# A last confirmation left to SyncE, three decayed chunks of keys instead of four, and two reordered splits in a linear-attention and mixture-of-experts layer

## The chip, the cores and the metric

The kernel runs on one core of one Trainium2 chip. The metric is the device time of one execution in microseconds (us); the median of several executions is compared. Each core has TensorE (PE in the rows), VectorE (DVE), ScalarE (ACT), GpSimd (POOL) and SyncE (SP), which run their own instruction queues and wait for each other through semaphores, and 16 DMA engines. The profile also shows when a sequencer (PEq, POOLq, SPq and so on) executes an instruction that its engine does not count as busy, among them a drain.

## What is computed

A layer over 4 x 1024 tokens of 512 values. The normalised input goes through a linear attention with 16 heads that decay per head, and through a mixture of 8 experts, of which each token takes its best two; both results are added to the input.

```python
x = L0_attn_x
xn = _layernorm(x, axis=-1)
x = x + _L0_attn_ref(xn, ...) + _L0_ffn_ref(xn, ...)

# attention, by chunks of 128 tokens: one state per head, carried from chunk to chunk
scores = jnp.einsum('bchd,bshd->bhcs', qb, kb) * D[None]
o_intra = jnp.einsum('bhcs,bshd->bchd', scores, vb)
o_inter = jnp.einsum('bchd,bhde->bche', qb, S) * q_decay[None, :, :, None]
S_new = chunk_decay[None, :, None, None] * S + jnp.einsum('bshd,bshe->bhde', kb * k_decay[None, :, :, None], vb)

# the gate, a norm per head, the output weights
o = group_rmsnorm_fused_gate(o, gate, norm_w, H)
return jnp.einsum('bnd,de->bne', o, Wo)

# experts: capacity 1280 slots each
dispatched = xr[dispatch_mask.reshape(-1) % S].reshape(E, C, d)
h = jax.nn.relu(jnp.einsum('ecd,edf->ecf', dispatched, w1))
expert_out = jnp.einsum('ecf,efd->ecd', h, w2)
out = jnp.einsum('ks,ksm->sm', combine_weights, rerouted)
```

The state after the last chunk of a sequence (`S_final`) is not part of the result. A sequence of 1024 tokens has eight chunks.

## The kernel before

Every product of single-precision matrices is made as three fast products of a high and a low part. ScalarE writes the high part (a rounded copy), VectorE the low part (value minus high part). A "split" below is such a pair, and `..._low` its half on VectorE.

**Attention.** The 32 tiles of 128 tokens are taken in 8 groups (`SUPERS`, index `g`) of 4 chunks (`TPG`); two groups make a sequence, so in odd groups the fourth chunk is the last of its sequence. In a group the heads are taken in 4 sets (`GROUPS`, index `i`). One pair of them is a unit, `u = 4 g + i`, 32 in all. In each unit TensorE makes in this order: the scores (`score`), the turned decayed keys (`turn_kd`, four transposes of 128 x 128 into `t_bank`), the gate (`project_gate`), the next unit's q, the updates of the state (`update_states`), the next unit's k, and the outputs (`attend`). GpSimd makes the decayed keys `kdT` (`decayed_k`, line 515) and queries; ScalarE copies the turned keys out (line 772); VectorE masks the scores (line 905) and runs the chain of states (`states`, lines 966 to 975). In odd groups `update_states` and `states` take three chunks already, while `decayed_k`, `turn_kd` and ScalarE's copy take all four.

In the second set of a group (`i == 1`) the outputs of the group before are projected: `project_out` makes four tiles into the banks `proj[0]` and `proj[1]` in turn, VectorE adds the input to each (`add_residual`, line 1003) in one of the two buffers `y_attn`, and SyncE stores each to the result. The third and fourth tile need the buffers of the first and second again, so they wait for those stores (`y_stored`). `project_gate` of the next unit writes `proj[1]`, so TensorE waits for all four (`y_ready`, line 1392).

**The passage to the experts** are units 29 to 31 and what follows. In unit 29 VectorE also makes the first four low parts of expert weights (`split_low`, line 1008) and reads two flags from memory (line 261). The first expert's first four blocks of 128 tokens are gathered into `y` by GpSimd (line 575), turned by TensorE (`turn_first`, line 1361), written as high part by ScalarE (`first_high`) and as low part by VectorE (`first_low`, line 1019). Block 3 uses the bank of block 0, so `turn_first(3)` waits for `first_low(0)` (`xT_lo_made`, line 1450). The first product of the experts waits for all four low parts, and `finish_out`, the last part of the attention's output, for `oT_low(31)`.

**Experts.** Each has 1280 slots in blocks of 4, 1, 1 and 4 tiles. GpSimd gathers the tokens (line 613) and adds each finished tile to the result by a scattered, adding DMA (`scatter`, line 626). `confirm` (line 629) then waits on GpSimd until those DMAs have landed and counts up `adds_over`, for which ScalarE, VectorE wait before they write `y` again. At the kernel's end SyncE waits for all stores and adds too (lines 457 to 460). Behind its last instruction each engine has a drain and then a barrier with all others (line 82 in the rows).

Nothing orders the work but the order in which it is written down for each engine, and the semaphores.

Of the kernel before, what the change touches and what calls it, by code (L numbers as in the profile page):

```python
# [70 lines left out]
def build(nc, x, log_decay, wq, wk, wv, wo, wg1, wg2, norm_w, w_route, w1, w2, out):  # L71
# [10 lines left out]
    with ExitStack() as ctx:  # L82
# [254 lines left out]
        def decay_cols(table_row):  # L337

            return table_row.unsqueeze(1).to_broadcast([P, TPG, P])

        def by_chunk(ap):
            return ap.rearrange("p (c s) -> p c s", c=TPG)

# [119 lines left out]
        def _(pool):  # L463
# [47 lines left out]
            def decayed_k(u):  # L511
                pool.wait_ge(S["k_ready"], u + 1)
                pool.wait_ge(S["decay_made"], 1)
                wait(pool, ("kd_turned", u))
                g_.tensor_tensor(by_chunk(kdT[:, :]), by_chunk(kT[:, :]), decay_cols(k_decay[:, u % GROUPS, :]),
                                 ALU.mult).then_inc(S["kdT_ready"], 1)

            def decayed_q(u):
                pool.wait_ge(S["q_ready"], u + 1)
# [123 lines left out]
            for e in range(EXPERTS):  # L643
                for j in range(1, LAST + 1):
                    gather(e, j)
                pool.wait_ge(S["add_rows_ready"], e + 1)
                for j in range(LAST):
                    scatter(e, j)
                    if j < LAST - 1:
                        confirm(e, j)  # L650
                if e < EXPERTS - 1:
                    pool.wait_ge(S["gather_rows_ready"], e + 2)
                    gather(e + 1, 0, (0, 1))
                confirm(e, LAST - 1)
                if e < EXPERTS - 1:
                    gather(e + 1, 0, (2, 3))
                scatter(e, LAST)
                confirm(e, LAST)

        @block.scalar  # L660
        def _(act):
# [107 lines left out]
            for u in range(ATTN_UNITS):  # L769
                g, i = u // GROUPS, u % GROUPS  # L770
                act.wait_ge(S["kd_turned"], u + 1)
                a.copy(kd[:, :, :], by_chunk(t_bank[:, :])).then_inc(S["kd_ready"], 1)
                act.wait_ge(S["gate_projected"], u + 1)
                wait(act, ("gated_ready", u))
                a.activation(tanh_g[:, :], proj[1][:, :], ACT.Tanh, scale=0.5).then_inc(S["tanh_ready"], 1)
                if u > 0:
                    square(u - 1)
                if u < ATTN_UNITS - 1:
                    silu_q(u + 1)
                    if u == ATTN_UNITS - 2:  # L780
                        for n in range(FPC, UNITS):
                            split_high(0, n)
                    silu_k(u + 1)
                if i == 2 and g < SUPERS - 1:
                    for j in range(TPG):
                        xnT_high(TPG * (g + 1) + j)
                if 1 < u < ATTN_UNITS - 1:
                    oT_high(u - 2)
                if i == GROUPS - 1 and g < SUPERS - 1:
                    gate_high(g + 1)  # L790
                    for j in range(TPG):
                        silu_v(TPG * (g + 1) + j)
                if u == ATTN_UNITS - GROUPS:
                    for n in range(FPC):
                        split_high(0, n)
# [52 lines left out]
        def _(dve):  # L848
# [109 lines left out]
            def states(u):  # L958

                g, i = u // GROUPS, u % GROUPS  # L960
                n = TPG if g % 2 == 0 else TPG - 1
                decay = chunk_decay[:, i:i + 1]
                dve.wait_ge(S["updated"], u + 1)
                dve.wait_ge(S["decay_made"], 1)
# [123 lines left out]
            for u in range(ATTN_UNITS):  # L1088
# [12 lines left out]
                if i == 2 and g < SUPERS - 1:  # L1101
                    for j in range(TPG):
                        xnT_low(TPG * (g + 1) + j)
                elif u > 1:
                    oT_low(u - 2)
                gate_output(u)
                if i == 2 and g < SUPERS - 1:
                    oT_low(u - 2)
# [2 lines left out]
                if i == 1 and g > 0:  # L1111
                    add_residual(TPG * (g - 1), proj[0])
                    if g < SUPERS - 1:
                        norm_pair(2 * (g + 1) + 1)
                    else:
                        for n in range(FPC):
                            split_low(0, n)
                    for j in range(1, TPG):
                        add_residual(TPG * (g - 1) + j, proj[j % 2])
                    if g < SUPERS - 1:  # L1120
                        normalise(TPG * (g + 1) + 2)
                        normalise(TPG * (g + 1) + 3)
                    else:
                        first_used = spares_of(dve, 0)
# [17 lines left out]
            turn_back(ATTN_UNITS - 2)  # L1142
            mean_square(ATTN_UNITS - 1)
            oT_low(ATTN_UNITS - 2)
            for i in range(BLOCKS[0] - 1):
                first_low(i)
            split_low(0, FPC)
            split_low(0, FPC + 1)
# [62 lines left out]
        def _(pe):  # L1211
# [91 lines left out]
            def turn_kd(u):  # L1303
                pe.wait_ge(S["kdT_ready"], u + 1)
                wait(pe, ("states_ready", u))
                turn(t_bank, kdT, TPG).then_inc(S["kd_turned"], 1)

            def project_gate(u):
                cols = slice(u % GROUPS * P, (u % GROUPS + 1) * P)
# [2 lines left out]
            def update_states(u):  # L1312
                g, i = u // GROUPS, u % GROUPS
                pe.wait_ge(S["kd_ready"], u + 1)
                pe.wait_ge(S["v_ready"], TPG * (g + 1))
                for c in range(TPG if g % 2 == 0 else TPG - 1):
                    last = mm(t_bank[:, c * P:(c + 1) * P], kd[:, c, :], v[:, c, i * P:(i + 1) * P], start=True, stop=True)  # L1317
                last.then_inc(S["updated"], 1)

# [251 lines left out]
```

## Time and profile before

| | |
|---|---|
| median of three runs | 2036.2 us (2036.11 to 2036.49) |
| profiled execution, its own time | 2036.99 us |
| its span, first to last instruction | 2035.3 us |
| TensorE busy | 2006.2 us (99%), 11064 matmuls |
| VectorE busy | 903.8 us (44%) |
| ScalarE busy | 553.1 us (27%) |
| GpSimd busy | 733.5 us (36%) |
| DMA, mean over the span | 74 GB/s |

The attention with the passage lies between 0 and about 555 us of the span, the experts behind it. In the 40 slices of the page TensorE shows 9 tenths or more everywhere but in the first and the last (7 each). So the places to look at are the few at which TensorE stands still, the span before its first and behind its last matmul, and the number of its instructions.

### The profile page before, as it was taken

The numbers are of one execution on the slowest core, as the hardware profiler recorded it, in microseconds if no ns is written. First come the engines' busy times: TensorE is split into PE (matmuls) and PEld (weight loads), VectorE is DVE, ScalarE is ACT, GpSimd is POOL, SyncE is SP. The second block draws the span as 40 slices with busy tenths as digits, with TensorE's granted clock in tenths as the row PEclk, the third lists the DMA queues.
The fourth block names the chain that finished last, engine by engine and source line by source line (L and its number), as shares of the span: only waits on it lengthen the run. The fifth ranks groups of instructions, "written<-read, shape, count | busy, mean of one in ns | idle before, by whom it ended". The sixth has DMA issues, their size and how long they took to land.

```text
span 2035.3 us, 27734 instructions
## 1 busy us (share of the span) xinstructions
PE 2006.2 (99%) x11064; PEld 1659.2 (82%) x11064; DVE 903.8 (44%) x1792; ACT 553.1 (27%) x986; POOL 733.5 (36%) x600
## 2 busy tenths in 40 slices
PE   7999999999999999999999999999999999999997
PEld 6888888888788888888888888888888888888886
DVE  7777777767752234334323422422342234324311
ACT  6322232223242123123212312421242123123211
POOL 4555544554442224323232431432142214223211
PEclk9999999999999999999999999999999999999999
DMA  7012021202352125214233421531162125224021
GB/s 236 30 64 85 32 75 63 85 28 79 103 163 38 42 51 153 40 60 114 64 68 70 130 45 52 127 67 31 47 156 42 37 48 159 38 62 110 28 32 21
DMA packets 85501, 151.37 MB, mean 74 GB/s; under 512 B 18304, under 2 KB 18304, under 8 KB 85360
## 3 DMA queue, kind: packets, MB, share of 16 engines
q1 hardware_dynamic: 61312, 105.64, 16.2%
q0 software_dynamic: 24048, 43.76, 12.1%
q8 instruction: 99, 1.62, 0.3%
q14 instruction: 42, 0.34, 0.1%
HBM read 109.82 MB, written 39.53 MB: 73 GB/s over the span
## 4 chain that ended last, share of the span: by engine, by line
PE 96%; DVE 1%; issue 1%; POOL 1%; DMA 1%; ACT 0%; DVEq 0%; SPq 0%; POOLq 0%
PE bank L1222 48%; PE bank L1486 34%; PE bank L1350 4%; PE bank L1229 2%; PE bank L1541 2%; PE bank L1276 1%; PE bank L1339 1%; PE bank L1317 1%; PE bank L1333 1%; PE bank L1250 1%; PE bank L1310 0%; DMA out_rows<-y_attn 0%; DVE scores L905 0%; POOL slot_table L559 0%; PE bank L1361 0%
## 5 line engine op out<-in xcount | busy, mean ns | idle before, releaser
L1169 DVE SCALAR_TENSOR_TENSOR h_lo<-bank,h_hi 128x512 fp32r<-128x512 f32 x254 | 175.4, 690 | 752.8 <-ACT h_hi L819 752.4
L613 POOL DMA_INDIRECT gathered<-xn_rows,gather_row x304 | 323.8, 1065 | 475.8 <-DVE x_blocks L1038 293.6
L1222 PE MATMUL bank<-xT_hi,w_hi 128*128 128x512 f32 x1024 | 398.7, 389 | 0.6 <-issue 0.6
L1222 PE MATMUL bank<-xT_lo,w_hi 128*128 128x512 f32 x1024 | 398.4, 389 | 0.0
L1222 PE MATMUL bank<-xT_hi,w_lo 128*128 128x512 f32 x1024 | 398.4, 389 | 0.0
L1486 PE MATMUL bank<-w_hi,h_hi 128*128 128x512 f32 x1016 | 395.2, 389 | 0.0
L1486 PE MATMUL bank<-w_lo,h_hi 128*128 128x512 f32 x1016 | 395.2, 389 | 0.0
L1486 PE MATMUL bank<-w_hi,h_lo 128*128 128x512 f32 x1016 | 395.2, 389 | 0.0
L819 ACT ACTIVATE h_hi<-bank 128x512 fp32r<-128x512 f32 x254 | 151.8, 597 | 806.2 <-PE bank L1222 806.0
L626 POOL DMA_INDIRECT out_rows<-y,add_row x80 | 128.9, 1611 | 543.8 <-ACT y L812 472.9
L1222 PEld LDWEIGHTS bank<-xT_hi,w_hi 128*128 128x128 f32 x1024 | 192.2, 188 | 41.9 <-issue 2.1
L1222 PEld LDWEIGHTS bank<-xT_hi,w_lo 128*128 128x128 f32 x1024 | 192.2, 188 | 39.9
L1222 PEld LDWEIGHTS bank<-xT_lo,w_hi 128*128 128x128 f32 x1024 | 192.3, 188 | 39.7
L1486 PEld LDWEIGHTS bank<-w_hi,h_lo 128*128 128x128 f32 x1016 | 190.7, 188 | 39.6
L1486 PEld LDWEIGHTS bank<-w_hi,h_hi 128*128 128x128 f32 x1016 | 190.8, 188 | 39.6
L1486 PEld LDWEIGHTS bank<-w_lo,h_hi 128*128 128x128 f32 x1016 | 190.7, 188 | 39.4
L1008 DVE TENSOR_TENSOR w_lo<-raw_weights,w_hi 128x512 fp32r<-128x512 f32 x256 | 167.6, 684 | 76.7 <-ACT w_hi L724 76.2
L724 ACT CAST w_hi<-raw_weights 128x512 fp32r<-128x512 f32 x256 | 149.8, 617 | 89.4 <-DMA raw_weights<-in_L_ffn_w 82.8
L567 POOL TENSOR_TENSOR head_scale<-mean_sq,minus_half 128x16 f32<-128x16 f32 x32 | 103.0, 3217 | 105.1 <-DVE mean_sq L912 104.9
L559 POOL DMA_INDIRECT slot_table<-record,slot_no x64 | 66.4, 1038 | 64.4 <-PE bank L1276 48.2
L905 DVE TENSOR_TENSOR scores<-bank,intra_decay 128x512 f32<-128x512 f32 x128 | 79.0, 677 | 14.1 <-PE bank L1276 13.1
L1043 DVE TENSOR_TENSOR xT_lo<-x_blocks,xT_hi 128x512 fp32r<-128x512 f32 x76 | 54.1, 712 | 57.6 <-ACT xT_hi L767 57.6
(203 smaller groups left out, 2355.3 us busy)
## 6 DMA issues: line engine op xcount, KB each, us to landing
raw_weights<-in_L_ffn_w SPq DMA_DIRECT2D x256, 256.0 KB, 11.8
x_in<-in_L_attn_x SPq DMA_DIRECT2D x32, 256.0 KB, 3.5
xn_rows<-xn SPq DMA_DIRECT2D x32, 256.0 KB, 2.5
x_res<-in_L_attn_x SPq DMA_DIRECT2D x32, 256.0 KB, 4.4
out_rows<-y_attn SPq DMA_DIRECT2D x28, 256.0 KB, 2.0
gathered<-xn_rows,gather_row POOLq DMA_INDIRECT x304
out_rows<-y,add_row POOLq DMA_INDIRECT x80, 5.0
attn_raw<-in_L_attn_Wq SPq DMA_DIRECT2D x4, 256.0 KB, 4.7
```

The source lines that it names most:

```text
L559: pool.indirect_dma_start(table[:, :], bass.IndirectOffsetOnAxis(ap=slot_no[:, t, i:i + 1], axis=0), record[:, t, i, :], None, bounds_chec ...
L567: g_.tensor_tensor(head_scale[:, u % 2, :], mean_sq[:, u % 2, :], minus_half[:, :], ALU.pow).then_inc(S["head_scale_ready"], 1)
L613: pool.indirect_dma_start(xg[:, nth % 2, q * P:(q + 1) * P], None, xn_pieces, bass.IndirectOffsetOnAxis(ap=gather_row[:, col, q:q + 1], ax ...
L626: pool.indirect_dma_start(out[:, :], bass.IndirectOffsetOnAxis(ap=add_row[:, col:col + 1], axis=0), y[:, i, :], None, compute_op=ALU.add). ...
L724: a.copy(unit_parts(u)[0], raw[:, u % UNITS, :]).then_inc(S["ffn_hi"], 1)
L819: a.activation(h_parts(e, j, f)[0][:, 0:n * P], h_bank[f % 2][:, 0:n * P], ACT.Relu).then_inc(S["h_hi_ready"], 1)
L905: v_.tensor_tensor(by_chunk(scores[:, r, :]), by_chunk(sc[r][:, :]), decay_cols(intra_decay[:, u % GROUPS * HPG + r, :]), ALU.mult).then_i ...
L1008: v_.tensor_tensor(lo, raw[:, u % UNITS, :], hi.bitcast(F32), ALU.subtract).then_inc(S["ffn_lo"], 1)
L1169: v_.scalar_tensor_tensor(lo[:, 0:n * P], h_bank[f % 2][:, 0:n * P], 0.0, hi[:, 0:n * P].bitcast(F32), ALU.max, ALU.subtract).then_inc(S[" ...
L1222: last = mm(dest, at(left[l], t), at_r(right[r], t), start=(i == 0), stop=(i == n - 1))
L1350: last = mm(bank[:, :], oT[l][:, t, part], (w_hi["o"], w_lo["o"])[r][:, t, :], start=(start and t == ks[0] and l == r == 0), stop=(stop an ...
L1486: last = mm(y_bank[i][:, :], hx[:, part], wx[c][:, f % FPC, :], start=(f == 0 and l == 0), stop=(f == FT - 1 and l == 2))
```

## The change

Four edits, in the files' own words:

```diff
+        def carried_chunks(u):
+
+            return TPG if u // GROUPS % 2 == 0 else TPG - 1
...
                 wait(pool, ("kd_turned", u))
-                g_.tensor_tensor(by_chunk(kdT[:, :]), by_chunk(kT[:, :]), decay_cols(k_decay[:, u % GROUPS, :]),
-                                 ALU.mult).then_inc(S["kdT_ready"], 1)
+                n = carried_chunks(u)
+                g_.tensor_tensor(by_chunk(kdT[:, :])[:, 0:n, :], by_chunk(kT[:, :])[:, 0:n, :],
+                                 k_decay[:, u % GROUPS, :].unsqueeze(1).to_broadcast([P, n, P]), ALU.mult).then_inc(S["kdT_ready"], 1)
...
                 scatter(e, LAST)
-                confirm(e, LAST)
+                if e < EXPERTS - 1:
+                    confirm(e, LAST)
...
-                a.copy(kd[:, :, :], by_chunk(t_bank[:, :])).then_inc(S["kd_ready"], 1)
+                n = carried_chunks(u)
+                a.copy(kd[:, 0:n, :], by_chunk(t_bank[:, :])[:, 0:n, :]).then_inc(S["kd_ready"], 1)
...
+                if u == ATTN_UNITS - 1:
+                    first_low(0)
                 gate_output(u)
...
                     add_residual(TPG * (g - 1), proj[0])
                     if g < SUPERS - 1:
                         norm_pair(2 * (g + 1) + 1)
-                    else:
+                    add_residual(TPG * (g - 1) + 1, proj[1])
+                    if g == SUPERS - 1:
                         for n in range(FPC):
                             split_low(0, n)
-                    for j in range(1, TPG):
-                        add_residual(TPG * (g - 1) + j, proj[j % 2])
+                    add_residual(TPG * (g - 1) + 2, proj[0])
+                    add_residual(TPG * (g - 1) + 3, proj[1])
...
             oT_low(ATTN_UNITS - 2)
-            for i in range(BLOCKS[0] - 1):
+            for i in range(1, BLOCKS[0] - 1):
                 first_low(i)
...
-                turn(t_bank, kdT, TPG).then_inc(S["kd_turned"], 1)
+                turn(t_bank, kdT, carried_chunks(u)).then_inc(S["kd_turned"], 1)
```

In the 16 units of odd groups GpSimd decays, TensorE turns and ScalarE copies three chunks instead of four. GpSimd no longer runs the last `confirm` (expert 7, last block); SyncE's waits at the end are as before. On VectorE two things change place: in unit 29 the second `add_residual` comes ahead of the four splits of weights, and in unit 31 `first_low(0)` comes ahead of `gate_output(31)`, out of the row behind it. The units of groups 0 to 6 keep their order.

VectorE in unit 29, before (`y_attn` is written by `add_residual`, `w_lo` by `split_low`, `first_row` are the first expert's token numbers):

```order
L983 STREAM_TRANSPOSE turned_odd<-gated 128x512
L1013 TENSOR_SCALAR first_row<-slot_rec 128x4
L1003 TENSOR_TENSOR y_attn<-bank,x_res 128x512
L1008 TENSOR_TENSOR w_lo<-raw_weights,w_hi 128x512 x4
L1003 TENSOR_TENSOR y_attn<-bank,x_res 128x512 x3
L261 TENSOR_LOAD spare_used
```

and now:

```order
L990 STREAM_TRANSPOSE turned_odd<-gated 128x512
L1020 TENSOR_SCALAR first_row<-slot_rec 128x4
L1010 TENSOR_TENSOR y_attn<-bank,x_res 128x512 x2
L1015 TENSOR_TENSOR w_lo<-raw_weights,w_hi 128x512 x4
L1010 TENSOR_TENSOR y_attn<-bank,x_res 128x512 x2
L261 TENSOR_LOAD spare_used
```

One addition has moved from behind the four splits to ahead of them.

VectorE in unit 31 and behind it, before (`xT_lo` is written by `first_low`, `gated` and `turned_odd` by `gate_output`, `squares` and `normed` belong to the norm per head):

```order
L997 TENSOR_TENSOR oT_lo<-normed,oT_hi 128x512
L981 SCALAR_TENSOR_TENSOR gated<-tanh_g,bank 128x512
L983 STREAM_TRANSPOSE turned_odd<-gated 128x512
L988 TENSOR_TENSOR squares<-turned_even,head_scale 128x512
L993 STREAM_TRANSPOSE normed<-squares 128x512
L911 TENSOR_REDUCE sum_sq<-squares 128x16
L912 TENSOR_SCALAR mean_sq<-sum_sq 128x16
L997 TENSOR_TENSOR oT_lo<-normed,oT_hi 128x512
L1019 TENSOR_TENSOR xT_lo<-bank,xT_hi 128x4x128 x3
L1008 TENSOR_TENSOR w_lo<-raw_weights,w_hi 128x512 x2
L1019 TENSOR_TENSOR xT_lo<-bank,xT_hi 128x4x128
```

and now:

```order
L1004 TENSOR_TENSOR oT_lo<-normed,oT_hi 128x512
L1026 TENSOR_TENSOR xT_lo<-bank,xT_hi 128x4x128
L988 SCALAR_TENSOR_TENSOR gated<-tanh_g,bank 128x512
L990 STREAM_TRANSPOSE turned_odd<-gated 128x512
L995 TENSOR_TENSOR squares<-turned_even,head_scale 128x512
L1000 STREAM_TRANSPOSE normed<-squares 128x512
L918 TENSOR_REDUCE sum_sq<-squares 128x16
L919 TENSOR_SCALAR mean_sq<-sum_sq 128x16
L1004 TENSOR_TENSOR oT_lo<-normed,oT_hi 128x512
L1026 TENSOR_TENSOR xT_lo<-bank,xT_hi 128x4x128 x2
L1015 TENSOR_TENSOR w_lo<-raw_weights,w_hi 128x512 x2
L1026 TENSOR_TENSOR xT_lo<-bank,xT_hi 128x4x128
```

One of the three low parts in a row has moved ahead of the gate.

## Rows read from the trace of the kernel before

**Rows 1.** Page, part 1: busy time, share, instructions of TensorE and its weight loads
```profile
PE 2006.2 (99%) x11064; PEld 1659.2 (82%) x11064; DVE 903.8 (44%) x1792; ACT 553.1 (27%) x986; POOL 733.5 (36%) x600
```

**Rows 2.** TensorE's waits, longest first: waiting line, awaited line, us in total, times, longest
```profile
PE bank L1229 <- DVE xn L872: 8.9, 1, 8.9
```

**Rows 3.** Timeline, TensorE, unit 29: start, us, line, operation, count, idle before
```profile
503.74 0.66 PE L1229 MATMUL bank<-ident,kdT 128*128 128x128 f32 x4
504.15 0.48 PE L1310 MATMUL bank<-g1T_parts,wg_parts 128*128 128x512 f32 x1
...
510.61 0.38 PE L1333 MATMUL bank<-qdT,carry 128*128 128x128 f32 x2
```

**Rows 4.** Timeline, VectorE: the last of unit 29's states
```profile
509.86 0.35 DVE L975 SCALAR_TENSOR_TENSOR state<-state,chunk_decay,update 128x128 f32<-128x128 f32 x1
```

**Rows 5.** Timeline, VectorE, behind unit 29: the splits, second and fourth residual
```profile
517.23 2.48 DVE L1008 TENSOR_TENSOR w_lo<-raw_weights,w_hi 128x512 fp32r<-128x512 f32 x4
519.63 0.68 DVE L1003 TENSOR_TENSOR y_attn<-bank,x_res 128x512 f32<-128x512 f32 x1
...
525.75 0.69 DVE L1003 TENSOR_TENSOR y_attn<-bank,x_res 128x512 f32<-128x512 f32 x1 [3.94 <-DMA out_rows<-y_attn]
```

**Rows 6.** Timeline, TensorE: last matmul of tiles 2 and 4; unit 30's gate
```profile
517.97 0.39 PE L1350 MATMUL bank<-wo_hi,oT_lo 128*128 128x512 f32 x1
...
523.41 0.39 PE L1350 MATMUL bank<-wo_hi,oT_lo 128*128 128x512 f32 x1
...
526.49 0.50 PE L1310 MATMUL bank<-g1T_parts,wg_parts 128*128 128x512 f32 x1 [1.00 <-DVE y_attn L1003]
```

**Rows 7.** Chain that ended last, start and us: the second residual's store
```profile
520.34 5.22 DMA out_rows<-y_attn
```

**Rows 8.** Page, part 6: DMA issues, count, KB each, median us from issue to landing
```profile
out_rows<-y_attn SPq DMA_DIRECT2D x28, 256.0 KB, 2.0
```

**Rows 9.** Timeline, VectorE, units 30 and 31: low part, masks, gate, last low part
```profile
534.33 1.55 DVE L997 TENSOR_TENSOR oT_lo<-normed,oT_hi 128x512 fp32r<-128x512 f32 x1 [0.69 <-ACT oT_hi L730]
...
537.14 2.45 DVE L905 TENSOR_TENSOR scores<-bank,intra_decay 128x512 f32<-128x512 f32 x4
...
545.34 0.69 DVE L981 SCALAR_TENSOR_TENSOR gated<-tanh_g,bank 128x512 f32<-128x512 f32 x1 [0.61 <-PE bank L1339]
...
552.39 0.68 DVE L1019 TENSOR_TENSOR xT_lo<-bank,xT_hi 128x512 fp32r<-128x512 f32 x1
```

**Rows 10.** Timeline, GpSimd: decayed keys of unit 31
```profile
534.05 1.27 POOL L515 TENSOR_TENSOR kdT<-kT,k_decay 128x512 f32<-128x512 f32 x1
```

**Rows 11.** Timeline, TensorE: around the turned first blocks, and the experts' first product
```profile
538.86 0.40 PE L1350 MATMUL bank<-wo_hi,oT_lo 128*128 128x512 f32 x1
539.64 2.83 PE L1361 MATMUL bank<-ident,y 128*32 128x128 f32 x96 [0.38 <-DVE scores L905]
...
548.53 0.39 PE L1350 MATMUL bank<-wo_hi,oT_lo 128*128 128x512 f32 x1
550.13 1.08 PE L1361 MATMUL bank<-ident,y 128*32 128x128 f32 x32 [1.21 <-DVE xT_lo L1019]
...
553.99 0.39 PE L1222 MATMUL bank<-xT_hi,w_hi 128*128 128x512 f32 x1
```

**Rows 12.** Line 82, sequencers' drains: ns min/median/max, first and last start
```profile
L82 PEldq DRAIN  x1: 4267/4267/4267, 2017.8 to 2017.8; - x1
...
L82 POOLq DRAIN  x1: 7173/7173/7173, 2027.9 to 2027.9; - x1
```

**Rows 13.** Line 634, the end of `confirm` on GpSimd's sequencer
```profile
L634 POOLq EVENT_SEMAPHORE  x32: 17/30/43, 654.8 to 2027.8; - x32
```

**Rows 14.** Chain that ended last: its last piece, the last adding scatter
```profile
2023.07 1.56 POOL out_rows L626
```

**Rows 15.** Timeline, GpSimd, unit 29: an indirect DMA and what follows it
```profile
510.23 0.97 POOL L559 DMA_INDIRECT slot_table<-record,slot_no  x1 [0.30 <-issue]
511.23 2.94 POOL L567 TENSOR_TENSOR head_scale<-mean_sq,minus_half 128x16 f32<-128x16 f32 x1
```

More of the change, by code:

```diff
@@ L960, in states @@
                 g, i = u // GROUPS, u % GROUPS
-                n = TPG if g % 2 == 0 else TPG - 1
+                n = carried_chunks(u)
                 decay = chunk_decay[:, i:i + 1]
@@ L1315, in update_states @@
                 pe.wait_ge(S["v_ready"], TPG * (g + 1))
-                for c in range(TPG if g % 2 == 0 else TPG - 1):
+                for c in range(carried_chunks(u)):
                     last = mm(t_bank[:, c * P:(c + 1) * P], kd[:, c, :], v[:, c, i * P:(i + 1) * P], start=True, stop=True)
```

## The prediction

> **What bounds the kernel now.** I read the page first: TensorE is busy for 2006.2 of 2035.3 us [rows 1], so only three things can shorten the span: fewer TensorE instructions, the moments at which TensorE stands still, and what lies behind its last matmul. The list of TensorE's waits comes next. The largest, 8.9 us, is the start, where the first tokens are normalised [rows 2]; the change does not touch it. All waits behind the first 60 us are three, in the passage to the experts: 1.00 us ahead of unit 30's gate, for the residual additions [rows 6]; 0.38 ahead of `turn_first`, for unit 31's masks; and 1.21 ahead of `turn_first(3)`, for `first_low(0)` [rows 11]. The reader is to see that each ends with VectorE, and that idle time counts from a matmul's modelled end. What is lost is more, start to start: matmuls follow each other every 0.23 us here (24 from 517.97 to 523.41 [rows 6]), so TensorE could have gone on at 538.86 + 0.23 = 539.09 and 548.53 + 0.23 = 548.76, and went on at 539.64 and 550.13: 0.55 and 1.37 lost, 0.16 more each than the waits say. Last I read the end. The last matmul's result is scattered by GpSimd from 2023.07 on, until 2024.63 [rows 14], its confirmation passes at 2027.8 [rows 13], and then GpSimd's drain starts, at 2027.9, and takes 7.17 us [rows 12]. That drain is what the span ends with: 2027.9 + 7.2 = 2035.1 of 2035.3.
>
> **Three chunks in odd groups.** Unit 29's four transposes start at 503.74, and the gate behind them starts at 504.15 [rows 3]: 0.41 us for four, 0.10 each. TensorE has no wait in units 4 to 29, so a transpose that goes shortens the span, unless something else becomes late. Nearest is the chain of states: in unit 29 its last step ends at 509.86 + 0.35 = 510.21, and `attend` starts at 510.61 [rows 3, 4]. That is 0.40 us of cover, and a unit that is shorter by 0.10 uses a quarter of it. With the cover gone the 0.10 would be worth nothing there. Units 4 to 7, 12 to 15, 20 to 23, 28 and 29 are 14: 14 x 0.103 = 1.4 us. Units 30 and 31 stand in the next term. GpSimd's `kdT` of 1.27 us [rows 10] should fall by a quarter, 0.3 us, ScalarE's copy likewise by at most a quarter of its time; neither is on TensorE's path in these units, where the queries' product lies between, so I cost them at nothing. Bounds: 0 (all cover gone) to 1.6 (all 16 turns).
>
> **The second residual ahead of four splits.** Before, four splits (2.48 us) hold the second addition until 519.63 [rows 5]. Its product's last matmul starts at 517.97 [rows 6] and lasts 0.39, so the addition can start at 518.4 and its store be issued at 519.1 instead of 520.34. That store took 5.22 us [rows 7], where the median of its kind is 2.0 [rows 8]; first gathers were under way beside it, and still are. It lands at 521.1 to 524.3. The fourth addition waited for it until 525.75 [rows 5]; its other condition, the fourth product, is met at 523.41 + 0.39 = 523.8. So it starts at 523.8 to 524.3, 1.4 to 1.9 us earlier. The splits now end near 521.6, and the third addition stands behind them, 0.5 us later than its product's end; nothing but the fourth addition waits behind it on VectorE, and this has time until 523.8. The weights' next loads are issued behind the last residual on SyncE's queue, so the later splits hold no load.
>
> TensorE's wait at the gate goes: 1.00 us, and 0.16 by the modelled end, 1.2. Unit 30's own turn is 0.1 shorter. From there VectorE's path to unit 31's masks decides when `turn_first` starts: `oT_low(28)` at 534.33 took 1.55 us [rows 9] beside GpSimd's `kdT`, which ran from 534.05 to 535.32 [rows 10]; other halves of this shape take 0.68 [rows 9]. With `kdT` 0.3 shorter it ends sooner. 1.2 + 0.1 + 0.3 = 1.6, and another 0.1 from unit 31's turn and the tight start of unit 30's `attend`: I take 1.7 us up to the start of `turn_first`. Bounds: 1.2 (only the gate's wait) and 2.1 (1.2 + 0.2 + 0.55 with the masks' wait gone too, + 0.1).
>
> **`first_low(0)` ahead of `gate_output(31)`.** VectorE stood idle for 0.61 us before that gate at 545.34 [rows 9], and a `first_low` takes 0.68 [rows 9], with starts about 0.6 apart in a row, as four splits of this shape in 2.48 us show [rows 5]. So it costs at most 0.1 there, and `turn_first(3)` no longer waits: 1.37 us. What is late next is `first_low(3)`. It ran from 552.39 to 553.07 [rows 9]; the experts' first product started at 553.99 [rows 11], and would now start at 552.62. As one `first_low` has left the row ahead of it, it ends near 552.5. That fits by 0.1, so I take 1.3. If it stayed at 553.07, 0.9 would be left: the lower bound.
>
> **The last confirmation.** GpSimd reaches its drain at the end of its last scatter, 2024.63, instead of 2027.9: 3.2 us. SyncE waits for the same adds as before, until about 2027.8, and then only for the barrier. What the drain does is not shown. Two rows speak for work of its own that moves with its start: it starts when all adds have landed and still takes 7.17 us [rows 12, 13], and in the middle of the kernel GpSimd goes on with other work 0.03 us after an indirect DMA (510.23 + 0.97 to 511.23 [rows 15]), so no 7 us of such an instruction are left over behind it. Against it stands TensorE's drain, 4.27 us from 2017.8 [rows 12], which covers its matmuls still in flight: a drain can contain waiting. Bounds: 0 (its time counts from the landing) to 4.8 (its 7.17 us count from the last issue at 2023.07 and hold the scatter: 2030.2 instead of 2035.1). I take 3.2, nearest to the row that starts with nothing in flight.
>
> The Trainium skill (Perfetto Trace Analysis, Sequencer-only Instruction (DRAIN, etc)) says that the profiler reports of such an instruction only its execution, and not the wait for semaphores ahead of it. By that rule GpSimd's 7.17 us are all the drain's own, and the sum stands at 7.6; TensorE's row shows that execution may still include what the engine has in flight, and by a drain that waits for the adds to land the sum would be 4.4.
>
> **Sum**, against the profiled execution: 1.4 + 1.7 + 1.3 + 3.2 = 7.6 us, from 2036.99 (span 2035.3) to 2029.4. The median of the runs stands at 2036.2, 0.8 below this execution, so the forecast is 2036.2 - 7.6 = **2028.6 us**.
>
> **Rivals.**
> 1. *The drain does not move* (the last edit does nothing): the drain waits for the adds, or its length counts from their landing. For it: TensorE's drain; against it: the rest of 7 us behind all landings. 2028.6 + 3.2 = 2031.8.
> 2. *The passage gains half*: the second store is held by the gathers as long as before and lands behind 524.3, or the wait of 1.37 turns into one for `first_low(3)` or `oT_low(31)`. For it: the 5.22 us of that store, and covers of 0.1; against it: the median of 2.0 and the idle VectorE ahead of the gate. 3.0 becomes 1.5: 2030.1.
> 3. *Slower than before: the drain is paid more than once.* The change lets it start while the last two adds are in flight. If it takes its 7.17 us for each add that it finds open, besides its own, it ends at 2024.63 + 3 x 7.17 = 2046.1 instead of 2035.1: 11.0 more, less 4.4 of the other edits, 2042.8. The mechanism decides the sign from 1.3 further lengths on: the drain has to end 4.4 us later than before, at 2039.5, to cancel the rest. One further length gives 2039.0 and a time just below before. Against it: no row shows a drain that depends on a number of transfers.
> 4. *The drain counts from the last issue*: 1.6 us more, 2027.0.
>
> **How the numbers follow.** The forecast has 0.57 (2027.7 to 2029.4), rival 1 has 0.20 (2031.0 to 2032.4), rival 2 0.13 (2029.4 to 2031.0), rival 3 0.04, rival 4 0.04, and 0.02 are left for what I have not seen. From 2027.0 to 2032.0 lie the forecast, rival 2, most of rival 1 and half of rival 4, about 0.87. A measurement of this kernel can tell some 0.2% from no change, 4.1 us: 2032.1 is the bound. Forecast, rivals 2 and 4 and nearly all of rival 1 lie below it: faster 0.89. Same 0.07, from rival 1 together with 2 and from one further drain. Slower 0.04, rival 3.
>
> **What would show it.** In the profile of the changed kernel: 112 transposes of `kdT` instead of 128, and no wait of TensorE in units 4 to 29; at unit 30's gate no wait, the fourth residual released by TensorE and not by a store; no wait at `turn_first(3)`, and at most 0.2 us at the experts' first product; at `turn_first` a rest of the wait for masks; GpSimd's drain starting at its last scatter's end, about 3 us ahead of SyncE's last wait, with the same 7.2 us. A drain longer by as much as it starts earlier is rival 1; waits that reappear at 550 to 556 us are rival 2; a drain over 10 us is rival 3. The prediction is wrong as a whole if a new wait of TensorE stands in the 14 units, or if the experts' part, which I take as unchanged, becomes longer.

## The result, and the profile after

The changed kernel takes 2030.11 us (median of 9 runs, 2029.56 to 2031.33), the kernel before beside it 2036.73 us (9 runs, 2034.13 to 2037.76). The ratio is 0.9969, with a 95% interval from 0.9960 to 0.9978: 6.3 us less, between 4.5 and 8.1. The forecast was 2028.6 us, 7.6 less; 7.6 lies inside that interval, so the runs alone do not show it to be too large. The two profiled executions stand at 2036.99 and 2029.56 us, with spans of 2035.3 and 2027.8.

The page of the changed kernel, part 1, the answer to [rows 1]:

```profile
PE 2003.6 (99%) x11048; PEld 1656.6 (82%) x11048; DVE 899.4 (44%) x1792; ACT 550.3 (27%) x986; POOL 723.9 (36%) x600
```

Sixteen transposes have gone from TensorE. Its waits in the changed kernel, in the columns of [rows 2] (waiting line, awaited line, us in total, times, longest):

```profile
PE bank L1239 <- DVE xn L879: 9.0, 1, 9.0
PE bank L1232 <- DVE wq_lo L898: 2.9, 1, 2.9
PE bank L1239 <- POOL kdT L520: 1.1, 1, 1.1
PE bank L1232 <- issue: 0.6, 2, 0.3
PE bank L1496 <- DVE h_lo L1179: 0.3, 1, 0.3
PE bank L1371 <- DVE scores L912: 0.2, 1, 0.2
```

The first four belong to the kernel's first microseconds, or are shares of a microsecond of issue. Of the three waits in the passage [rows 6, 11] only the one for masks is left (`scores`, 0.2). One line is new: 0.3 us in the experts, for `h_lo`, the low part of an activation on VectorE.

Timeline of VectorE behind unit 29 in the changed kernel, the answer to [rows 5]: start, us, operation, idle before and its releaser.

```profile
516.25 0.69 DVE L1010 TENSOR_TENSOR y_attn<-bank,x_res 128x512 f32<-128x512 f32 x1 [1.58 <-PE bank L1360]
516.86 2.49 DVE L1015 TENSOR_TENSOR w_lo<-raw_weights,w_hi 128x512 fp32r<-128x512 f32 x4
519.27 0.69 DVE L1010 TENSOR_TENSOR y_attn<-bank,x_res 128x512 f32<-128x512 f32 x1
521.69 0.69 DVE L1010 TENSOR_TENSOR y_attn<-bank,x_res 128x512 f32<-128x512 f32 x1 [1.74 <-PE bank L1360]
```

The second residual now stands ahead of the four splits, and the fourth is released by TensorE's product, no longer by a store. Further on, GpSimd's keys of unit 31, VectorE around `gate_output(31)`, and TensorE at unit 30's gate, `turn_first` and the experts' first product, answering [rows 6, 9, 10, 11]:

```profile
530.35 1.00 POOL L520 TENSOR_TENSOR kdT<-kT,k_decay 128x384 f32<-128x384 f32 x1 [0.35 <-ACT kT L708]
```

```profile
540.68 0.68 DVE L1026 TENSOR_TENSOR xT_lo<-bank,xT_hi 128x512 fp32r<-128x512 f32 x1
541.36 0.69 DVE L988 SCALAR_TENSOR_TENSOR gated<-tanh_g,bank 128x512 f32<-128x512 f32 x1
...
547.81 0.69 DVE L1026 TENSOR_TENSOR xT_lo<-bank,xT_hi 128x512 fp32r<-128x512 f32 x1
```

```profile
522.99 0.47 PE L1320 MATMUL bank<-g1T_parts,wg_parts 128*128 128x512 f32 x1
...
535.67 2.83 PE L1371 MATMUL bank<-ident,y 128*32 128x128 f32 x96 [0.25 <-DVE scores L912]
...
548.49 0.39 PE L1360 MATMUL bank<-wo_hi,oT_lo 128*128 128x512 f32 x1
548.71 0.40 PE L1232 MATMUL bank<-xT_hi,w_hi 128*128 128x512 f32 x1
```

`first_low(0)` runs ahead of the gate without pushing it off its operands, the last `first_low` starts at 547.81, and the experts' first product follows the matmul before it by 0.22 us, the usual distance, without a wait. It starts at 548.71 instead of 553.99 [rows 11].

The end: the sequencers' drains of line 82 (ns min/median/max, first and last start), answering [rows 12], and the last two pieces of the chain that ended last:

```profile
L82 PEldq DRAIN  x1: 4267/4267/4267, 2013.6 to 2013.6; - x1
...
L82 POOLq DRAIN  x1: 8975/8975/8975, 2018.6 to 2018.6; - x1
```

```profile
2017.67 0.94 issue
2018.61 1.79 POOLq L82
```

GpSimd's drain row now begins 0.23 us ahead of the last scatter, which runs from 2018.85 to 2020.41. The first 1.79 us of its 8.98 pass until that scatter has ended; the other 7.18 are as long as the 7.17 of before, and they end the span.

Matching every matmul of the two traces gives the shift along the program (changed minus before, us):

| stretch | forecast | measured |
|---|---|---|
| the first 60 us | 0 | -0.78 |
| three chunks, 14 units | -1.4 | -1.35 |
| second residual (with the turns of units 30 and 31), up to `turn_first` | -1.7 | -1.79 |
| `first_low(0)` | -1.3 | -1.31 |
| the experts, from the first product to the last | 0 | +1.05 |
| behind the last matmul | -3.2 | -3.22 |
| span | -7.6 | -7.4 |

In this pair of executions the four terms stand within 0.1 us each. Two things are left to explain: the 1.05 us that the experts give back, and why the medians show about 1 us less than the pair does. The first row is no effect of the change: in the other profiles of this document the first 60 us come out up to 1.6 us longer or 0.7 shorter than in the changed kernel's, and 0.7 shorter for the same program run again.

### The profile page after: what moved, and what is told of

It is laid out like the page before. It is cut to its first block, busy times and chain, and to the rows that moved or that the text cites. A ratio compares the mean times of both kernels' runs of the same rounds, so it can differ in the third digit from the quotient of the medians.

```text
span 2027.8 us, 27700 instructions
## 1 busy us (share of the span) xinstructions
PE 2003.6 (99%) x11048; PEld 1656.6 (82%) x11048; DVE 899.4 (44%) x1792; ACT 550.3 (27%) x986; POOL 723.9 (36%) x600
## 4 chain that ended last, share of the span: by engine, by line
PE 97%; ACT 1%; issue 1%; DVE 0%; POOL 0%; DMA 0%; POOLq 0%; ACTq 0%
PE bank L1232 49%; PE bank L1496 34%; PE bank L1360 4%; PE bank L1239 2%; PE bank L1551 2%; PE bank L1286 2%; PE bank L1349 1%; PE bank L1327 1%; PE bank L1343 1%; PE bank L1260 1%; PE bank L1320 0%; PE bank L1371 0%; ACT intra_decay L679 0%; DMA out_rows<-x_res 0%; DMA ld_row<-in_L_attn_log_decay 0%
## 5 line engine op out<-in xcount | busy, mean ns | idle before, releaser
L618 POOL DMA_INDIRECT gathered<-xn_rows,gather_row x304 | 319.7, 1052 | 478.7 <-DVE x_blocks L1045 294.0
```

Of the source, the lines that this page charges most:

```text
L618: pool.indirect_dma_start(xg[:, nth % 2, q * P:(q + 1) * P], None, xn_pieces, bass.IndirectOffsetOnAxis(ap=gather_row[:, col, q:q + 1], ax ...
```

## Experiments

### One edit at a time

Four kernels, each the one before with a single edit. A median of the kernel before beside them: 2036.78 us.

**The last confirmation alone.**

```diff
                 scatter(e, LAST)
-                confirm(e, LAST)
+                if e < EXPERTS - 1:
+                    confirm(e, LAST)
```

> The kernel before with the last confirmation on GpSimd taken out, and nothing else. Theory (the drain's 7.2 us are its own work and move with its start): GpSimd's drain ends 7.2 us behind the end of the last scatter, the span behind the last matmul falls by 3.2 us (from 13.7 to 10.5), and the median by 3.2 us. Rival (the drain waits for the adds and counts from their landing): the drain is shown longer by as much as it starts earlier, and the time does not move. Second rival (a further length for each add in flight): 7.2 to 11 us slower.

2033.44 us, ratio 0.9985 (0.9975 to 0.9994): 3.1 us less by the ratio. Its drain is the changed kernel's to the nanosecond, 8.975 us, and lies 7.18 us behind the last scatter. The term of 3.2 us stands by itself.

**Three chunks alone** (`decayed_k`, `turn_kd` and ScalarE's copy with `carried_chunks`).

```diff
...
-                turn(t_bank, kdT, TPG).then_inc(S["kd_turned"], 1)
+                turn(t_bank, kdT, carried_chunks(u)).then_inc(S["kd_turned"], 1)
```

> The kernel before with three chunks of decayed keys in odd groups on GpSimd, TensorE and ScalarE, and nothing else. Theory (TensorE bounds every unit): each of the 14 units from 4 to 29 that lie in odd groups is 0.10 us shorter, 1.4 us by the gate of unit 30; the wait there for the fourth residual stays at 1.0 us, since VectorE and the store are not touched, and grows at most by unit 30's own 0.1. Then 1.4 to 1.7 us faster. Rival (the chain of states has no cover): the units keep their length and TensorE shows a wait at its attend; 0.

2035.97 us, ratio 0.9996 (0.9986 to 1.0005). The units shrink by 1.37 us in its trace, as forecast; the time can't be told from no change. TensorE's waits show one reason, a line that the kernel before does not have:

```profile
PE bank L1492 <- DVE h_lo L1175: 0.8, 1, 0.8
```

**The second residual alone.**

```diff
-                    else:
+                    add_residual(TPG * (g - 1) + 1, proj[1])
+                    if g == SUPERS - 1:
                         for n in range(FPC):
                             split_low(0, n)
-                    for j in range(1, TPG):
-                        add_residual(TPG * (g - 1) + j, proj[j % 2])
+                    add_residual(TPG * (g - 1) + 2, proj[0])
+                    add_residual(TPG * (g - 1) + 3, proj[1])
```

> The kernel before with the second residual ahead of the four splits, and nothing else. Theory (the store of the second residual held the fourth): that store is issued 1.2 us earlier, the fourth addition is released by TensorE, the wait of 1.0 us at unit 30's gate goes, and unit 31's masks come 1.5 us earlier, so that the turned first blocks start 1.4 to 1.6 us earlier; the wait of 1.2 us for the low part of block 0 stays. 1.2 to 1.6 us faster. Rival (the gathers hold the store as long as before): the fourth addition still waits for the store, 0 to 0.5 us. In the changed kernel the experts' part lost 0.7 us at its second and third product; if that comes from the stores being packed closer to the loads by this edit, it shows here too, as a last store landing over 3 us from its issue; if it is chance, it needs not.

2035.52 us, ratio 0.9995 (0.9985 to 1.0005). In its trace the gate's wait is gone (1.26 us less there), and the fourth residual is released by TensorE. By the runs the edit can't be told from nothing. The reason stands in the two kernels above: they keep the old order of residuals and splits, and still have no wait at unit 30's gate. Timeline of the kernel with the last confirmation alone, VectorE's fourth residual, then TensorE's gate:

```profile
523.48 0.69 DVE L1004 TENSOR_TENSOR y_attn<-bank,x_res 128x512 f32<-128x512 f32 x1 [2.53 <-DMA out_rows<-y_attn]
```

```profile
524.38 0.48 PE L1311 MATMUL bank<-g1T_parts,wg_parts 128*128 128x512 f32 x1
```

The residual still waits for the store, but 2.53 us instead of 3.94 [rows 5], and the gate does not wait at all. The store took 5.22 us in the profile of before [rows 7], and 3.83, 3.74 and 3.76 in the three other profiles with the old order. In the trace of before one of its 16 completions came at 525.56, the last but one at 524.13; a 16 KB packet of the queue that the page calls "instruction" (q8) had occupied one DMA engine for 0.88 us from 523.26 on. So the wait of 1.00 us was in one of four executions with the old order, the one I had. Matching the matmuls shows what the edit is worth without it. From unit 29's query products to `turn_first` the kernel with the last confirmation alone, whose attention is unchanged, is 1.41 us shorter than the kernel before, and this kernel 1.48; three chunks alone, with the old order, make 1.80 there, and the changed kernel 1.80 too. Beside executions without the wait the reordering is worth 0.1 us or less.

**`first_low(0)` alone.**

```diff
+                if u == ATTN_UNITS - 1:
+                    first_low(0)
                 gate_output(u)
...
-            for i in range(BLOCKS[0] - 1):
+            for i in range(1, BLOCKS[0] - 1):
```

> The kernel before with the low part of block 0 ahead of unit 31's gate, and nothing else. Theory (that low part alone held the fourth block's turn): the wait of 1.2 us ahead of that turn goes, the waits for the fourth residual (1.0) and the masks (0.4) stay, and the experts' first product starts 1.3 us earlier; 1.3 us faster. Rival (the next low part or the gate takes its place): a wait of 0.5 to 1.3 us at the experts' first product or at the last part of the attention's output; 0 to 0.8 us faster.

2037.19 us, ratio 1.0004 (0.9995 to 1.0014): no gain. Its trace shows `turn_first(3)` 1.31 us earlier, as forecast, and then this among TensorE's waits:

```profile
PE bank L1488 <- DVE h_lo L1171: 0.9, 1, 0.9
```

With the next two products behind it that wait costs 1.2 us: in this trace, the first expert gives back what the passage gained. The profiled execution is the fastest of the ten (2035.32), and unit 30's gate does not wait in it either, so it shows where the gain goes and not what the median does.

### Where the new wait comes from

The wait for `h_lo` hangs on the last store of the attention's output: ScalarE's next split of weights waits until it has landed (`y_stored`), the activation stands behind that split, and VectorE's `h_lo` behind the activation. Timelines of ScalarE and of VectorE in the changed kernel:

```profile
559.66 1.66 ACT L730 CAST w_hi<-raw_weights 128x512 fp32r<-128x512 f32 x3 [7.38 <-DMA out_rows<-x_res]
561.23 0.59 ACT L826 ACTIVATE h_hi<-bank 128x512 fp32r<-128x512 f32 x1
```

```profile
562.13 0.68 DVE L1179 SCALAR_TENSOR_TENSOR h_lo<-bank,h_hi 128x512 fp32r<-128x512 f32 x1
```

In all twelve profiles that split starts 0.15 us behind the landing, and `h_lo` 2.62 us behind it, each within 0.01 us. The last store is issued 7.6 us behind the experts' first product in all traces; in nine of twelve it lands late (10.64 or later in the table). Its landing counted from that product, the wait as the list of waits has it, the start of the product behind `h_lo` (how much later it comes, counted from the experts' first product too, than in the kernel before), and the start and length of the 16 KB "instruction" packet nearest to it, in all twelve profiles:

| kernel | packet starts, us | its length, us | last store lands, us | wait for `h_lo`, us | product later by, us |
|---|---|---|---|---|---|
| before | 3.00 | 0.94 | 9.84 | 0 | 0 |
| residual alone | 2.94 | 1.14 | 9.84 | 0 | 0 |
| confirmation alone | 2.98 | 1.41 | 10.19 | 0 | 0 |
| changed, padded (below) | 7.48 | 1.18 | 10.64 | 0 | 0.33 |
| drains (below) | 7.45 | 1.29 | 10.67 | 0.2 | 0.36 |
| drain after landing (below) | 8.36 | 0.93 | 10.78 | 0.3 | 0.47 |
| changed | 7.38 | 1.41 | 10.80 | 0.3 | 0.49 |
| no drain (below) | 7.51 | 1.33 | 10.88 | 0.4 | 0.57 |
| early drain (below) | 7.44 | 1.36 | 10.89 | 0.4 | 0.59 |
| changed, again (below) | 7.82 | 1.10 | 10.98 | 0.5 | 0.68 |
| three chunks alone | 7.48 | 1.67 | 11.25 | 0.8 | 0.95 |
| `first_low(0)` alone | 7.54 | 1.69 | 11.33 | 0.9 | 1.03 |

The wait grows with the landing, from 0.2 us at 10.67 to 0.9 at 11.33. The list counts from a matmul's modelled end and so shows too little: start to start, the product comes later by the landing less 10.30 us, within 0.01 us, in all nine late profiles. And in the eight profiles where the packet lies at 7.4 to 7.8, the store lands 1.9 to 2.1 us behind the packet's end, while 15 of the 16 parts of the store are complete 2.0 us after its issue: by these times, one part stands behind the packet. The DMA view of the changed kernel from 556 to 558 us (packets, MB, share of 16 engines; then the store in flight, KB, us to landing):

```profile
q8 instruction: 1, 0.02, 4.4%
issues: line engine op xcount, KB each, median us to landing
out_rows<-x_res SPq DMA_DIRECT2D x1, 256.0 KB, 3.2
```

4.4% of 16 engines in 2 us is one engine for 1.41 us. In the kernel with the confirmation alone the last store, in the view from 559 to 560 us, has no such packet beside it:

```profile
out_rows<-x_res SPq DMA_DIRECT2D x1, 256.0 KB, 2.6
```

These packets come about once in 250 of TensorE's instructions, weight loads counted (99 in the kernel), so I took them for its program. If their place hung on the count of TensorE's instructions ahead of it, padding should move it.

**The changed kernel, padded:** three more waits of TensorE in each of units 0 to 30, on semaphores that have long been passed; the trace shows 45 instructions more.

```diff
+                pe.wait_ge(S["consts_made"], 12)
+                pe.wait_ge(S["decay_made"], 1)
+                pe.wait_ge(S["carry_zero"], 1)
```

> The changed kernel with three more waits in TensorE's program in each of 31 units, all for semaphores that have long passed; 45 more instructions are left of them, so that the fetch of TensorE's program lies about as far back as in the kernel before (which had 32 more). Theory F (the fetch collides with the last stores): the fetch lies near 3 us behind the experts' first product instead of 7.4, the last store lands 2.2 to 2.6 us from its issue, TensorE has no wait for the second low part, and the experts' part is 0.5 to 1.0 us shorter; the median is lower by as much, less what the waits cost (they run ahead of the matmuls). Rival (the edits themselves pack stores and loads): the last store still lands over 3 us from its issue and the wait stays.

2029.25 us, ratio 0.9965 (0.9953 to 0.9978), the same as the changed kernel. The packet did not move: it starts 7.48 us behind the first product. The list of waits has none for `h_lo`, yet the product still comes 0.33 us later than in the kernel before, with a packet of 1.18 us and the store landing at 10.64. And `first_low(0)` alone has as many instructions of TensorE as before, and yet its packet lies at 7.54 and not at 3.0. What places the packet is open. That it holds up the store rests on the times in the table, as no run takes it away; what a late landing costs, the last column shows.

**The changed kernel once more**, nothing edited.

> The changed kernel once more, for a second profile. If the wait of TensorE for the second low part of the hidden values (0.3 us here, 0.8 and 0.9 in two of the single edits, none in two others) goes with where TensorE's program is fetched, the fetch of 16 KB lies at 7.4 us behind the experts' first product again, one of the 16 engines is held by it for 1.4 us or more, the last store lands over 3 us from its issue, and the wait is there again. If it is chance, the fetch and the wait may lie elsewhere.

2029.22 us. Wait for `h_lo` 0.5 us, drain 8.975 us: the same picture as in the first profile.

### What the drain is

Behind the last matmul 10.0 us are left in the changed kernel, 7.18 of them GpSimd's drain by itself. Two kernels take it away in two manners.

**An early drain:** the changed kernel, with one drain of GpSimd put where it idles in the last expert, ahead of the last four scatters.

```diff
                 confirm(e, LAST - 1)
+                if e == EXPERTS - 1:
+                    pool.drain()
```

> The changed kernel with one more drain on GpSimd, behind the last expert's next-to-last confirmation, some 60 us ahead of its last scatters, where GpSimd has nothing else to do. Theory W (a drain goes through what GpSimd has issued since the last drain, some 450 transfers here): the early drain takes about 7 us beside TensorE's work, the last one has four transfers left and ends with the last landing, about 3.2 us behind the last scatter instead of 7.2; the span is 3.5 to 4 us shorter than that of the changed kernel. Theory C (a drain has a constant length once GpSimd has issued transfers): both drains take 7.2 us and the time stays. Theory L (it waits for landings): it stays too, with a short early drain.

2026.11 us (2024.78 to 2027.10), ratio 0.9950 (0.9934 to 0.9967) to the kernel before. Its drains, the early one (line 661) and the closing one (line 82):

```profile
L661 POOLq DRAIN  x1: 6847/6847/6847, 1951.2 to 1951.2; - x1
```

```profile
L82 POOLq DRAIN  x1: 5329/5329/5329, 2018.0 to 2018.0; - x1
```

6.85 us are paid at 1951, where nobody waits for them, and the closing drain ends 3.54 us behind the last scatter instead of 7.18.

**No drain:** the changed kernel, with the block opened so that it emits no closing drain for GpSimd.

```diff
-        block = ctx.enter_context(nc.Block())
+        block = ctx.enter_context(nc.Block(no_gpsimd_drain=True))
```

> The changed kernel with a closing barrier by semaphores alone, without GpSimd's drain; SyncE still waits for all stores and adds. If the drain alone is what the span ends with, the span ends about 0.2 us behind SyncE's last wait: 3.7 us shorter than the changed kernel. If something else takes GpSimd as long (its transfers' upkeep), the time stays.

2026.43 us (2025.49 to 2027.12), ratio 0.9951 (0.9934 to 0.9967). SyncE's waits for the adds (line 464) now come last, until 2024.3 of a span of 2024.8:

```profile
L464 SPq EVENT_SEMAPHORE  x3: 17/28/28, 2019.1 to 2024.3; - x3
```

Both beat the changed kernel by some 3 to 4 us, and both end where the last adds land. The next two runs ask what the length of a drain goes by, and what the 3.54 us are.

**Three more drains:** one in the fourth expert, two in a row in the last.

```diff
                 confirm(e, LAST - 1)
+                if e in (EXPERTS // 2 - 1, EXPERTS - 1):
+                    pool.drain()
+                if e == EXPERTS - 1:
+                    pool.drain()
```

> The changed kernel with three more drains of GpSimd: one in the fourth of the eight experts, and two in a row in the last expert, where the run with one had 6.85 us, followed by a closing drain of 5.33 us. What is asked is the length of each. Drain that pays for every indirect DMA since the last one (6.85 us for 448 of them, 0.0153 each): some 4.0 us in the fourth expert (some 260 of them), 2.9 for the first of the two in a row (some 190), near 0 for the second, 5.3 for the closing one. Drain with a fixed length of its own: near 7 for each of the four, also for the second of the pair. A drain that pays once in a program: near 7 in the fourth expert, then near 0 twice, and 5.3 at the end. The total time is that of the run with one early drain, 2025 to 2027, if GpSimd has the time for 7 us in the fourth expert, and up to 7 more if it has not.

2027.68 us (one run). Lines 661, 663 and 82 (the first row is the drain in the fourth expert, its maximum, and the first of the pair, its minimum):

```profile
L661 POOLq DRAIN  x2: 4827/8824/12820, 1209.2 to 1954.1; - x2
...
L663 POOLq DRAIN  x1: 46/46/46, 1959.0 to 1959.0; - x1
...
L82 POOLq DRAIN  x1: 5077/5077/5077, 2020.6 to 2020.6; - x1
```

The drain in the fourth expert begins while six gathers are still being worked off; the last of them ends at 1216.59, and the drain 5.47 us later. The first of the pair takes 4.83 us, with 192 indirect DMAs since the drain before it, the second 0.05 us, with none.

**The early drain, and GpSimd waiting itself for the last adds:**

```diff
                 confirm(e, LAST - 1)
+                if e == EXPERTS - 1:
+                    pool.drain()
...
                 scatter(e, LAST)
-                if e < EXPERTS - 1:
-                    confirm(e, LAST)
+                confirm(e, LAST)
```

> The run with one early drain (2026.1; early drain 6.85 us, closing drain 5.33 us from 0.23 us ahead of the last scatter, 3.5 us behind that scatter's end) with the first edit of the change taken back: GpSimd waits itself for the last adds, so the closing drain starts when nothing is in flight. If the 3.5 us behind the scatter were the drain waiting for the adds to land, the closing drain is now short, under 0.5 us, and the time stays within 0.5 us of 2026.1. If 3.5 us are the drain's own work, it ends 3.5 us behind the landing: some 2029.5.

2027.03 us (one run). Early and closing drain:

```profile
L661 POOLq DRAIN  x1: 6847/6847/6847, 1952.6 to 1952.6; - x1
```

```profile
L82 POOLq DRAIN  x1: 369/369/369, 2024.7 to 2024.7; - x1
```

With nothing in flight and four indirect DMAs behind it, the drain takes 0.37 us. So nearly all of the 3.54 us of the early-drain run were the adds landing: the last lands at 2023.17 there, and the drain ends at 2023.37. By the indirect DMAs since the drain before, with nothing in flight: 0.05 us for none, 0.37 for 4, 4.83 for 192, 6.85 for 448, 7.17 for 452 [rows 12]. The drain is longer the more was issued since the last one, though not in proportion: of my three theories the first has the direction, none the curve. That it is the indirect DMAs it pays for is not shown: the stretches with more of them are also longer in time and hold more of GpSimd's other work.

## Why the prediction came out as it did

1. **Three chunks, 1.4 us.** Measured 1.35 in the pair, 1.37 with the edit alone: 0.096 us per unit for the 0.103 of [rows 3]. No new wait stands in the 14 units; the cover of 0.40 us was enough. In units 30 and 31 the same edit made another 0.4, which the sum had in the next term.
2. **The second residual, 1.7 us.** 1.79 in the pair, with no wait at the gate, `kdT` down from 1.27 to 1.00 us, and the masks' wait from 0.38 to 0.25. But this term was mis-sized as a term of the median: what it has besides the gate's wait comes, as in the working, from the three chunks (0.4), and the new order itself is worth 0.1 us or less where the gate does not wait. Its largest part, "TensorE's wait at the gate goes: 1.00 us, and 0.16 by the modelled end, 1.2", is a wait that three of four profiles with the old order do not have. I read the 5.22 us of that store against a median of 2.0 [rows 7, 8], and asked only whether it would stay as long in the changed kernel, not whether it was long in most executions of the kernel before. The profiled execution stood 0.8 us above the median of three (0.3 above that of the nine beside the changed kernel); I subtracted the whole sum from the median all the same. Against the profiled execution the sum gave 2029.4, and the profiled execution of the changed kernel took 2029.56. That these agree within 0.2 us is in part luck: the 0.78 us of the first 60, no effect of the change, offset most of the 1.05 that the experts lost.
3. **`first_low(0)`, 1.3 us.** 1.31 in the pair and alone. VectorE took it without delay for the gate, and what I named as late next, `first_low(3)`, ended in time.
4. **The last confirmation, 3.2 us.** 3.22 in the pair, 3.1 alone. The closing drain's 7.18 us behind the scatter are its own work, in whose shadow the adds land. Rivals 1, 3 and 4 fall: the drain neither counts from the landing, nor pays for open transfers, nor counts from the last issue. The Trainium skill (Perfetto Trace Analysis, Sequencer-only Instruction (DRAIN, etc)) says that the profiler reports of such an instruction only its execution, without the wait for semaphores ahead of it; the rows of before agree, where the drain starts once the confirmation has passed [rows 12, 13]. That execution is not the drain's own work alone: 1.79 us of the 8.98 pass with the running scatter, and nearly all of the 3.54 us that end the early-drain run are adds in flight.
5. **"The experts' part, which I take as unchanged."** This step failed, and by the prediction's own last sign the whole counts as wrong. From the first product to the last the experts' part became 1.05 us longer in the pair: 0.7 at the second and third product of the first expert, by the wait for `h_lo` (0.3 as listed, 0.49 start to start, and what follows it), and 0.35 in steps of 0.2 to 0.5 us further on, which other profiles show with either sign and whose cause stays open. I had looked for waits that reappear at the gate, at `turn_first(3)` and at the first product; this one reappears 14 us behind it, where a store that is 2.0 us long in 15 of its 16 parts is held up in the last one.

The median of 2030.11 lies 0.7 us above the range given to the forecast (2027.7 to 2029.4), in that of rival 2. Rival 2 had the size of the outcome right (2030.1) and the places wrong: in the pair no gain of the passage itself was lost. The wait that takes back its part lies in the experts, and another part was in the kernel before only in some executions. With the gate's 1.2 left out and 0.7 for `h_lo` taken off, the terms make 1.4 + 0.5 + 1.3 + 3.2 - 0.7 = 5.7 us; measured are 6.3, between 4.5 and 8.1. The four edits alone, by their ratios, add up to 3.1 + 0.8 + 1.0 - 0.8 = 4.1 us, each with an interval of some 2 us either way, which does not speak against a plain sum. That the wait in one execution of four accounts for the missing part of the median is argued from single profiles and not shown by the runs.

## What to carry to other kernels

A wait that hangs on the one slow completion of a DMA can be a draw and not a property of the kernel, as here at the gate, in one execution of four: before its removal is counted, compare that DMA with its kind, and set the sum against the profiled execution that shows it, not against the median. A gain at a passage is followed to the next consumer of the same stores, not only to the next instruction. And where GpSimd has issued many indirect DMAs, look at its closing drain as a cost of the program: a drain put early, where GpSimd idles, took it off the end here (2026.1 us against 2030.1).

## What I had not expected of the hardware

- GpSimd's drain takes 7.17 us after 452 indirect DMAs although all have landed, 0.37 us after 4, and 0.05 us straight behind another drain. It can be paid ahead of time.
- With only four indirect DMAs since the drain before, a drain still waits for what is in flight: 3.54 us behind the last scatter in the early-drain run, against 0.37 us where the adds had been waited for.
- One 16 KB packet of the "instruction" queue took 0.9 to 2.4 us in these profiles, on one DMA engine, and where one lay beside the attention's last store, of 256 KB, one of the store's 16 parts completed 1.0 to 1.7 us behind the others.
